# Bias products in one group per set, wider ScalarE instructions, and graph layers with scores in PSUM

**Profile.** The page is one execution under the profiler, slowest core; times in us unless marked ns, Lnnn a source line. Parts: engine busy times, 40 slices in busy tenths (PEclk is TensorE's granted clock), DMA queues, the critical chain, the costliest instruction groups (busy, mean ns, idle before and its releaser), DMA issues.

```text
span 1717.6 us, 39601 instructions
## 1 busy us (share of the span) xinstructions
PE 1481.7 (86%) x10393; PEld 1248.0 (73%) x10393; DVE 1348.7 (79%) x5442; ACT 1253.7 (73%) x2796; POOL 1313.7 (76%) x1164
## 2 busy tenths in 40 slices
PE   3776069999999999999999997765489789999998
PEld 2665058888888888888888886654477679989985
DVE  4999999999999999999999995999945234344539
ACT  2777279999999999999999994776133445556642
POOL 3776379999999999999999994776377777744564
PEclk9999579999999999999999998999569899999999
DMA  8300000000000000000000000000312222222273
GB/s 251 130 0 0 0 1 1 0 0 0 0 0 0 0 0 0 0 0 0 0 0 0 0 0 1 1 0 1 98 52 62 75 79 87 86 68 69 72 221 107
DMA packets 81988, 62.84 MB, mean 37 GB/s; under 512 B 12752, under 2 KB 71120, under 8 KB 81936
## 3 DMA queue, kind: packets, MB, share of 16 engines
q1 hardware_dynamic: 72848, 43.48, 9.1%
q0 software_dynamic: 9088, 18.76, 3.2%
HBM read 28.89 MB, written 33.32 MB: 36 GB/s over the span
## 4 chain that ended last, share of the span: by engine, by line
PE 60%; POOL 17%; issue 10%; DVE 9%; ACT 2%; SPq 1%; DMA 1%; POOLq 0%; DVEq 0%; ACTq 0%
PE ps L672 28%; PE ps L685 12%; PE ps L668 7%; POOL rows_in L1031 7%; PE ps L1192 5%; PE ps L1181 4%; POOL rows_out L1274 3%; POOL rstd L322 2%; POOL spare L339 2%; DVE X L1319 2%; DVE ps L508 1%; POOL nr L332 1%; POOL spare L331 1%; DVE fst L487 1%; PE ps L1041 1%
## 5 line engine op out<-in xcount | busy, mean ns | idle before, releaser
L672 PEld LDWEIGHTS ps<-WT,GTr 128*128 128x128 f32 x3840 | 448.3, 192 | 101.7 <-ACT GTr L598 100.8
L672 PE MATMUL ps<-WT,GTr 128*128 128x128 f32 x3840 | 494.1, 282 | 0.0
L524 DVE BATCH_NORM_STATS2 cst<-wide 128x6 f32<-128x128 f32 x1920 | 416.3, 279 | 42.0 <-ACT wide L593 39.0
L651 POOL TENSOR_TENSOR wide<-wide,vr 128x512 f32<-128x512 f32 x360 | 415.9, 1183 | 9.4
L646 POOL TENSOR_TENSOR vr<-vvar,half 128x16 f32<-128x16 f32 x120 | 347.9, 2899 | 51.0 <-DVE vvar L554 51.0
L593 ACT ACTIVATE wide<-TH 128x512 f32<-128x512 f32 x480 | 315.4, 657 | 28.4 <-DVE TH L516 28.4
L516 DVE TENSOR_TENSOR TH<-ps,TH 128x512 f32<-128x512 f32 x480 | 325.5, 678 | 0.0
L598 ACT COPY GTr<-ps 128x512 f32<-128x512 f32 x480 | 285.5, 596 | 23.4 <-PE ps L685 9.8
L587 ACT ACTIVATE TH<-ps 128x512 f32<-128x512 f32 x480 | 293.8, 612 | 10.6 <-DVE ps L508 10.6
L685 PE MATMUL ps<-ident,wide 128*128 128x128 f32 x1920 | 252.0, 275 | 56.7 <-POOL wide L651 52.4
L685 PEld LDWEIGHTS ps<-ident,wide 128*128 128x128 f32 x1920 | 219.6, 143 | 58.5 <-issue 54.0
(11 more groups left out here) (186 smaller groups left out, 2197.3 us busy)
## 6 DMA issues: line engine op xcount, KB each, us to landing
small<-rows_in SPq DMA_DIRECT2D x78, 130.0 KB, 2.2
rows_in<-empty SPq DMA_DIRECT2D x2, 4940.0 KB, 20.2
X<-in_x SPq DMA_DIRECT2D x8, 512.0 KB, 7.2
wide<-rows_out SPq DMA_DIRECT2D x16, 256.0 KB, 5.2
spare<-rows_out SPq DMA_DIRECT2D x16, 256.0 KB, 5.0
out<-X SPq DMA_DIRECT2D x16, 256.0 KB, 2.4
rows_out<-cap,ydst POOLq DMA_INDIRECT x156, 2.3
spare<-in_L_ffn_W1p SPq DMA_DIRECT2D x8, 256.0 KB, 5.8
```

The source lines that it names most:

```text
L524: nc.vector.bn_stats(cst[:, k, 4 * j + i, :], GG[:, q, j, i * C:(i + 1) * C]).then_inc(fs["bn"], 1)
L651: nc.gpsimd.tensor_tensor(gg, gg, vr[:, k, lo:hi].unsqueeze(2).broadcast_to([P, hi - lo, C]), ALU.mult).then_inc(fs["scaled_p"], 1)
L672: last = nc.tensor.matmul(ps[:, j, i * C:(i + 1) * C], GTr[:, 4 * r + j, i * P:(i + 1) * P], WT[:], start=False, stop=(i == 3), skip_group ...
```

**Starting point.**

| what | before |
|---|---|
| median of three executions | 1718.92 us (1717.83 to 1721.0) |
| profiled execution, its own time | 1719.8 us |
| its span | 1717.6 us |
| TensorE (PE) busy | 1481.7 us, 86% |
| VectorE (DVE) busy | 1348.7 us, 79% |
| GpSimd (POOL) busy | 1313.7 us, 76% |
| ScalarE (ACT) busy | 1253.7 us, 73% |
| PE's share of the chain that ended last | 60% |

**Computes.**

```python
x = x + L0_gnn(layernorm(x))     # graph layer 0
x = x + L0_ffn(layernorm(x))     # the chain
x = x + L1_gnn(layernorm(x))     # graph layer 1
x = x + L1_ffn(layernorm(x))     # mixture of experts
...
# graph layer, for each batch
Wh = h @ W;  s_i = Wh @ a1;  s_j = Wh @ a2
e = leaky_relu(s_i[:, None] + s_j[None, :], 0.2)      # masked by adj
h_prime = softmax(e) @ Wh
return elu(h_prime)
...
# chain: 30 times
h = h + 0.01 * tanh(h)
h = h * sigmoid(h)
h = layernorm(h) * ln_w + ln_b
h = h @ W.T + b
```

**Patch.** In the chain TensorE does the four bias products of a set in one group ahead of the set's `z` products, and transposes lag three sets in place of two; the fourth group alternates between banks 3 and 7. SiLU and the copies from PSUM take 1,024 columns. VectorE's order for a set L becomes hp 0, statistics of groups 2 and 3 of set L-1 with hp 1 between them, hp 2 and 3 with the variance steps around them, then statistics of groups 0 and 1 of set L; ScalarE's becomes tanh 0, scale(L-3), tanh 1, copy, tanh 2, SiLU, tanh 3, copy, SiLU. In the graph layers scores and their maxima, and the exponentials of h, lie in PSUM; statistics are taken two batches ahead; GpSimd normalises with one operation per tile; ScalarE takes the positive part and GpSimd makes two additions to X. The transposes of xn and the projections share a bank, and the transposed probabilities have one bank. GpSimd's steps of a graph layer are unrolled.

```diff
+        sj = ps[:, 0:2, 0:N]
+        q = ps[:, 2:4, :].rearrange("p k (t n) -> p k t n", t=HB)
+        pv = ps[:, 6:8, 0:N]
+        he = pv
+        XW = 5
...
+        S = ps[:, 0:2, N:N + HB]
+        n1 = ps[:, 0:2, N + HB:N + 2 * HB]
+        rl = scratch(2, HB, C)
...
@@ graph_vector
-                a, c, b = s.back(-1), s.back(1), s.back(2)
+                a, c, b, d, f = s.back(-2), s.back(1), s.back(2), s.back(4), s.back(5)
...
-                    nc.vector.tensor_scalar(t2[:, f.slot], he[:, f.slot], 1.0, -1.0, ALU.min,
+                    nc.vector.tensor_scalar(t3[:, f.slot].rearrange("p t c -> p (t c)"), he[:, f.slot], 1.0, -1.0, ALU.min,
                                             ALU.add).then_inc(g["t2"], 1)
...
-                    nc.vector.scalar_tensor_tensor(out=t3[:, f.slot], in0=hn[:, f.slot], scalar=0.0, in1=t2[:, f.slot],
-                                                   op0=ALU.max, op1=ALU.add).then_inc(g["t3"], 1)
@@ graph_pool
+                a, x, f = s.back(-2), s.back(-1), s.back(6)
+                if f:
+                    p.wait_ge(g["t2"], f.i + 1)
+                    nc.gpsimd.tensor_tensor(Xb(f.i), Xb(f.i), t3[:, f.slot], ALU.add).then_inc(g["done"], 1)
+                if x:
+                    p.wait_ge(g["rstd"], x.i + 1)
+                    if not x.first(2):
+                        p.wait_ge(g["xnT_ps"], x.i - 1)
+                    for t in range(HB):
+                        nc.gpsimd.tensor_scalar(xn[:, x.slot, t, :], Xb(x.i)[:, t, :], nmean[:, x.slot, t:t + 1],
+                                                rstd[:, x.slot, t:t + 1], ALU.add, ALU.mult).then_inc(g["xn"], 1)
+                if f:
+                    p.wait_ge(g["relu"], f.i + 1)
+                    p.wait_ge(g["done"], 2 * f.i + 1)
+                    nc.gpsimd.tensor_tensor(Xb(f.i), Xb(f.i), rl[:, f.slot], ALU.add).then_inc(g["done"], 1)
                 if a:
                     p.wait_ge(g["var"], a.i + 1)
...
                     nc.gpsimd.tensor_tensor(rstd[:, a.slot, :], ve[:, a.slot, :], half[:, 0:HB],
                                             ALU.pow).then_inc(g["rstd"], 1)
-                    nc.gpsimd.tensor_tensor(xn[:, a.slot], Xb(a.i), bc(rstd), ALU.mult).then_inc(g["nr"], 1)
-                    nc.gpsimd.tensor_tensor(nr[:, a.slot, :], nmean[:, a.slot, :], rstd[:, a.slot, :],
-                                            ALU.mult).then_inc(g["nr"], 1)
...
-                    nc.gpsimd.tensor_tensor(xn[:, a.slot], xn[:, a.slot], bc(nr), ALU.add).then_inc(g["xn"], 1)
@@ graph_tensor
                     for t in range(HB):
-                        last = nc.tensor.transpose(ps[:, 0, t * P:(t + 1) * P], xn[:, a.slot, t, :], ident[:])
+                        last = nc.tensor.transpose(ps[:, XW, t * P:(t + 1) * P], xn[:, a.slot, t, :], ident[:])
@@ graph_scalar
-                    nc.scalar.activation(he[:, e.slot], hn[:, e.slot], ACT.Exp).then_inc(g["he"], 1)
+                    nc.scalar.activation(he[:, e.slot], hn[:, e.slot].rearrange("p t c -> p (t c)"), ACT.Exp).then_inc(g["he"], 1)
...
+                    nc.scalar.activation(rl[:, e.slot], hn[:, e.slot], ACT.Relu).then_inc(g["relu"], 1)
@@ chain
+        def zbank(r, j):
+            return 7 if j == 3 and r % 2 else j
@@ chain_scalar
+            def silu(L, r, h):
+                a_.wait_ge(fs["hp"], L * 4 + (2 * h + 2))
...
+                nc.scalar.activation(GG[:, r, 2 * h:2 * h + 2, :], TH[:, r % 2, 2 * h:2 * h + 2, :], ACT.Silu,
+                                     scale=1.0 / HS).then_inc(fs["silu"], 1)
+            def copy(M, r, h):
+                a_.wait_ge(fs["tr"], M * 4 + (2 * h + 2))
+                nc.scalar.copy(GTr[:, 4 * r + 2 * h:4 * r + 2 * h + 2, :], ps[:, 4:6, :]).then_inc(fs["gt"], 1)
@@ chain_tensor
-            def zpair(L, r, j0):
-                pair = (j0, j0 + 1)
-                for j in pair:
...
-                    nc.tensor.matmul(ps[:, j, :], ones3[:], vrow[:], start=True, stop=False, skip_group_check=True)
+            def bias(L, r):
...
+                    t_.wait_ge(fs["hp"], (L - 1) * 4 + 3)
+                for j in range(4):
+                    nc.tensor.matmul(ps[:, zbank(r, j), :], ones3[:], vrow[:], start=True, stop=False,
+                                     skip_group_check=True)
+            def z(L, r, j):
+                t_.wait_ge(fs["gt"], (L - SETS) * 2 + (j // 2 + 1))
...
+                    bias(L, r)
+                    z(L, r, 0)
+                    z(L, r, 1)
+                if lag3:
+                    tr(L - 3, q, 0)
+                    tr(L - 3, q, 1)
+                if now:
+                    z(L, r, 2)
+                    z(L, r, 3)
+                if lag3:
+                    tr(L - 3, q, 2)
+                    tr(L - 3, q, 3)
```

More of the change, by code:

```diff
@@ L238, in body @@
             def body(s):
-                a, c, b = s.back(-1), s.back(1), s.back(2)
+                a, c, b, d, f = s.back(-2), s.back(1), s.back(2), s.back(4), s.back(5)
                 if a:
+                    if not a.first(2):
+                        v.wait_ge(g["xn"], HB * a.i - 2)
                     for t in range(HB):
-                        if t == 0 and not a.first(2):
-                            v.wait_ge(g["xn"], a.i - 1)
                         nc.vector.bn_stats(st[:, a.slot, t, :], Xb(a.i)[:, t, :]).then_inc(g["stats1"], 1)
@@ L246, in body @@
                     v.wait_ge(g["w02"], b.i + 1)
+                if a:
+                    v.wait_ge(g["stats1"], HB * a.i + HB)
                 if b:
-                    k = b.slot
                     for t in range(HB):
[L250 to L253, removed]
+                        last = nc.vector.scalar_tensor_tensor(out=q[:, b.slot, t, :], in0=q[:, b.slot, t, :],
+                                                              scalar=wh[:, b.w4, t, C:C + 1], in1=w02[:, b.slot, t, :],
                                                               op0=ALU.add, op1=ALU.max)
                     last.then_inc(g["leaky"], 1)
-                f = s.back(5)
                 if f:
                     v.wait_ge(g["he"], f.i + 1)
+                    if not f.first(2):
+                        v.wait_ge(g["done"], 2 * f.i - 2)
                 if c:
+                    k = c.slot
                     v.wait_ge(g["wh"], c.i + 1)
@@ L280, in body @@
                     v.wait_ge(g["score"], 5 * c.i + 2)
-                    nc.vector.tensor_tensor(z2[:, k, :], S[:, k, :], wh[:, w4, :, C], ALU.add).then_inc(g["score"], 1)
+                    nc.vector.tensor_tensor(z2[:, k, :], S[:, k, :], wh[:, c.w4, :, C], ALU.add).then_inc(g["score"], 1)
                 if a:
@@ L378, in body @@
                     if not a.first(2):
[L379 to L382, removed]
+                        t_.wait_ge(g["score"], 5 * a.i - 5)
+                    nc.tensor.matmul(sj[:, a.slot, :], Wa2b[n][:], xnT[:, a.slot, :], start=True, stop=True)
                     for t in range(HB):
-                        last = nc.tensor.matmul(ps[:, 1, t * (C + 2):(t + 1) * (C + 2)],
+                        last = nc.tensor.matmul(ps[:, XW, t * (C + 2):(t + 1) * (C + 2)],
                                                 xnT[:, a.slot, t * P:(t + 1) * P], Wext[n][:], start=True, stop=True)
@@ L444, in graph_pipeline, with pipeline4 @@
             pipeline4(eng, body, B, tail)
-        def pipeline4(eng, body, total, tail):
+        def pipeline4(eng, body, total, tail, loop=True):
             lo, un = 8, 4
@@ L465, in back @@
                     return it
-            for s in range(-1, lo):
+            for s in range(-2, lo if loop else total + 7):
                 body(S4(s, s % 4))
+            if not loop:
+                return
             with eng.Fori(0, trips) as k:
@@ L527, in slot @@
                 M = L - 1
+                f6 = cst[:, k]
                 if hps:
@@ L540, in slot @@
                 if hps:
-                    bn(L, 1 - k, r, 0)
+                    hp(2)
                 if lag1:
@@ L605, in scale, with slot @@
                 last.then_inc(fs["scaled_a"], 1)
-            def slot(L, r, lag2=True, ahead=True):
-                for j in range(4):
-                    silu(L, r, j)
-                    if j < 2:
-                        tanh(L, r, j + 2)
-                    elif ahead:
-                        tanh(L + 1, (r + 1) % SETS, j - 2)
-                    if lag2 and j == 1:
-                        scale(L - 2, (r - 2) % SETS)
-                    if lag2:
-                        copy(L - 2, (r - 2) % SETS, j)
-            tanh(0, 0, 0)
-            tanh(0, 0, 1)
+            def slot(L, r, now=True, lag3=True):
+                q = (r - 3) % SETS
+                if now:
+                    tanh(L, r, 0)
+                if lag3:
+                    scale(L - 3, q)
+                if now:
+                    tanh(L, r, 1)
+                if lag3:
+                    copy(L - 3, q, 0)
```

(75 more changed lines are left out.)

108 lines of the change are left out of this document (40 added, 68 removed).

**Effect.** New time over old: 0.9659, so faster.

The changed kernel takes 1660.08 us (1658.84 to 1662.32, four executions) against 1718.72 us; the ratio is 0.9659 with a 95% interval of 0.9644 to 0.9673. The profiled spans, 1717.6 and 1657.0 us, differ by 60.6 us, and three groups cut them into stages: the first bias product (the chain begins), the last addition of the chain's output to X (the second graph layer may begin) and GpSimd's last addition to X (the second graph layer ends).

The account below looks back on a forecast made before the run. The prediction took TensorE to bound the chain and a loop of waits between GpSimd and VectorE to bound the graph layers. 1719 less 12 (chain) and 23 (graph layers) gave 1684 us, range 1662 to 1710.

Parts of the forecast that it names:

- the closed loop set the pace of the graph layers: Graph layers, 4.4 us per batch: GpSimd's power waits 0.94 us for VectorE's nmean, in a loop that spans two batches.
- 4.0 us per batch: Graph layers with the loop open: engines' own work is the limit, 0.4 us less in some 64 steps, 25 us.
- the ends of the longer pipeline: Graph layers: a loss of 2 us, taken off the 25 us gain.
- a second addition at 0.96: GpSimd in the graph layers: it gains this addition, loses the nr product and a rescaling, and comes to 3.7 to 3.9.
- somewhat less: VectorE's clamp in the graph layers, probably shorter with scores and exponentials in PSUM; VectorE then at about 3.5 us per batch.
- The bias group in the chain: TensorE in the chain: one group of four bias products, 6.67 us per set in place of 6.78, about 12 us.
- VectorE has little room: Chain: a caution that a part of the 12 us gain may not arrive.
- The feared loss in the chain: VectorE's order stalls ScalarE: 7.2 us per set, 50 us more, 1746 us in all; chance of slower 0.11.
- the graph layers' term: Both graph layers: 25 us less from shorter batches, minus 2 at the pipeline's ends, so 23 us.

**Why the prediction was right in direction and wrong in size.**

**Main cause.** The two graph layers gave some 40 of the 59 us: a batch took 3.54 us in place of 4.29. Opening the loop of waits gave the smaller part of it. The larger part came behind the opened loop: VectorE lost an instruction, and the instructions of VectorE and GpSimd became shorter, in good part because the two engines no longer ran against each other as they had. Per batch of the second layer, with the numbers of the four kernels:

| | statistics one batch ahead | two ahead, power a step earlier |
|---|---|---|
| VectorE and GpSimd work as before | 4.29 us (kernel before) | 4.06 us |
| work as after the change | 4.49 us | 3.54 us (kernel after) |

The lookahead, statistics two batches ahead, opens the loop of statistics, power, normalisation, projections and scores, which spans two batches. With it alone in the kernel before, 1718.9 us became 1710.4, and VectorE was then the limit, busy for 69.2 of 70 us. The rest is the work: scores and exponentials in PSUM, the positive part of ELU given to ScalarE, and a shorter normalisation on GpSimd with a new order of its steps. These three undone together, with the lookahead kept, cost 36.9 us (1696.9); undone singly they cost 7.8, 8.5 and 1.6, the last within the noise.

With only the lookahead undone the changed kernel took 1712.1 us, 52 us more, so the change as built needs it. But the 4.49 us aren't the old loop with shorter work. In that run VectorE's clamp, min(exp(h), 1) - 1, waited 37.1 us in all for GpSimd's second addition to X, while the power on GpSimd, ahead of that addition, waited for VectorE's nmean, behind the clamp: a new loop that goes round once per batch. What a batch would have taken with the old loop closed and this wait absent isn't known.

**That the closed loop set the pace of the graph layers: right.** GpSimd's power waited 0.94 us per batch for nmean. Followed along the waits of the kernel before, through normalisation, projections, wh, scores and nmean, it is 8.69 us from one power to the next but one, two batches at 4.3 (from the chain of waits, start and us):

```profile
1113.49 0.90 POOL rstd L322
...
1122.18 0.83 POOL rstd L322
```

With the loop open GpSimd was gone from the chain of waits, though by itself that gave 8.5 us only.

**"4.0 us per batch" after that: the step that failed.** Measured were 3.54. I took the engines' own work as the limit, which was right, and mis-sized it: I added new work to old busy times and left the instructions at the durations that they had before. That gave 3.5 us per batch for VectorE, 3.8 for ScalarE and 3.7 to 3.9 for GpSimd, and I put the pace above them all. Their busy times after the change (80.40, 81.87 and 69.51 of 85 us) make 3.35, 3.41 and 2.89 us per batch. So a batch fell by 0.75 us, from 4.29 (I had counted 4.4), in place of 0.4, and 40 us came where I had 23. (62 steps of 0.75 would be 46 us; some 6 us went at the ends of the longer pipeline, for which I had allowed 2.)

The old durations were in good part a product of what the other engine did beside them. From before to after, GpSimd's addition to X fell from 0.961 to 0.729 us, its power from 0.844 to 0.704, VectorE's clamp from 0.762 to 0.420, each maximum of the leaky ReLU from 0.582 to 0.488. With the positive part alone put back on VectorE the power was at 0.804 again; with all three parts of the work undone the addition was at 0.943, the clamp at 0.693 and the leaky maximum at 0.582. I had priced a second addition at 0.96, and it cost 0.73. The whole normalisation I left near its old price, and it cost 2 x 0.448 = 0.90 where three instructions had taken 0.61 + 0.34 + 0.69 = 1.64. ScalarE, whose exponentials now read PSUM, took 0.469 instead of 0.500 for each of the two. I had allowed the clamp "somewhat less", and let no other instruction become shorter.

**The bias group in the chain: mechanism right, size too small.** I gave it 0.11 us per set, one change of work less, 12 us; no row showed that 0.1. The set went from 6.78 to 6.62 us, 18 us in all; with the pairs put back the chain took 813.9 us as in the kernel before, and the kernel 1676.8. Taking a bias pair out from between transposes and z frees time three times: 0.10 us in the bias itself (0.96 against 2 x 0.53), 0.10 in the transposes ahead (0.97 to 0.87) and 0.10 in the z products behind (1.89 to 1.79). Of that 0.14 went to a new wait for VectorE's hp. My doubt that VectorE has little room was right in kind and is this wait. The chain is no longer TensorE's alone: of the chain of waits that ended last TensorE has 31% where it had 60, and VectorE 28% where it had 9.

**The feared loss in the chain did not come.** I feared that VectorE's new order would stall ScalarE and bring a set to 7.2 us. ScalarE, with 1,024-wide SiLU and copies, kept up; the wait of 0.14 us per set is the loss that the trace shows.

**The range.** 1662 was its low end and 1660.1 the result: the graph layers' term was the one with the least proof in the rows, and its error, 17 us, is most of the 24 us missed; the chain's is 6.

**What stays open.** The shorter normalisation was undone together with the order of GpSimd's steps, so whether the form of the old one or the place of the addition beside the clamp lengthens VectorE isn't told apart. Nor was the old normalisation tried with SBUF operands but the Relu kept. The bias group wasn't tried in the chain's old order, and the lookahead wasn't undone without the new wait of the clamp.

**What to carry to other kernels.**

When engines share a pace, look for the loop of waits first, and price the work behind it second: opening the loop alone may give little (8.5 us here), because the next limit stands right behind. An experiment that undoes one part can close another loop than the one it was meant for (4.49 us per batch against 4.29 in the kernel before), so see in its trace which wait ends last before you call its loss the price of that part. Durations read from a trace in which two engines disturb each other are no prices for the changed kernel; look for the shortest instance of the same instruction and what ran beside it. On a TensorE without a gap, as in this chain, a small product between two long runs cost more than its own time: 0.10 us in the run on either side.

**What the runs showed of the hardware.**

VectorE's clamp of 128x256 float32, min(exp(h), 1) - 1, took anything from 278 to 821 ns in the kernel before, where it reads and writes SBUF, and 411 to 426 ns in all 64 cases in the kernel after, where it reads PSUM. From the view of that line in the kernel before:

```profile
L264 DVE TENSOR_SCALAR spare<-spare x64: 278/808/821, 45.4 to 1200.3; 128x256 f32<-128x256 f32 x64
```

and after:

```profile
L267 DVE TENSOR_SCALAR spare<-ps x64: 411/424/426, 44.1 to 1141.4; 128x256 f32<-128x256 f32 x64
```

Two instances early in the kernel before show what goes with the difference (timeline):

```profile
44.36 0.89 POOL L339 TENSOR_TENSOR spare<-spare,nr 128x256 f32<-128x256 f32 x1
45.45 0.28 DVE L264 TENSOR_SCALAR spare<-spare 128x256 f32<-128x256 f32 x1
...
52.85 0.97 POOL L336 TENSOR_TENSOR X<-X,spare 128x256 f32<-128x256 f32 x1
53.15 0.81 DVE L264 TENSOR_SCALAR spare<-spare 128x256 f32<-128x256 f32 x1
```

With GpSimd just done it takes 0.28 us; begun 0.3 us into GpSimd's addition it takes 0.81, until about the addition's end (53.82 and 53.96). From PSUM it is slower than its best, and in 64 cases it varied by 15 ns.

The Trainium skill, in the page "SBUF — State Buffer", section "Who interferes with whom", says that VectorE and GpSimd share a pair of SBUF ports, taken for a whole instruction by a VectorE instruction in a two-port mode or with two SBUF inputs, and that a VectorE instruction with at most one SBUF input outside those modes doesn't contend. The clamp has one input, and the section lists its operation, tensor_scalar, among those that can enter a two-port mode; no row here names the mode. By that rule the clamp from PSUM should be steady, and the one within SBUF, if it runs in that mode, should wait for GpSimd; the trace agrees, with 411 to 426 ns against 278 to 821. The section also says that whoever starts first makes the other wait. With the operands back in SBUF the changed kernel fits that: there GpSimd's normalisation went from 448 to 661 ns while the clamp fell to 304; for which of VectorE's instructions it waited isn't told apart.
